# A two-layer attention and mixture-of-experts kernel: shared experts moved out of the first stage, projections a slot earlier, output products a slot later

## The chip, the cores and the metric

One core of one Trainium2 chip runs the whole kernel. The core has five engines that this text names by their short names: PE (matrix products), ACT (activations), DVE (vector work), POOL (here: small vector work and the issue of indirect DMAs) and SP (here: the issue of plain DMAs). The metric is the device time of one launch in microseconds (us); lower is better. Three runs of the kernel before took 793.33, 795.72 and 801.68 us, a median of 795.72.

## The reference, cut to what matters

2048 tokens of 256 values, all in float32, go through four steps, each added to the tokens:

```python
x = x + L0_xattn(layernorm(x), ctx, ctx, Wq, Wk, Wv, Wo)      # 8 heads, over sequences of 64 tokens
x = x + L0_ffn(layernorm(x), ...)                             # 16 experts, top 2, and a shared expert
x = x + L1_xattn(layernorm(x), ctx, mask)                     # masked attention over ctx
x = x + L1_ffn(layernorm(x), ...)                             # 32 experts, top 6, and a shared expert
...
# L0_ffn (T tokens, E = 16, inner width 176; the shared expert has inner width 352)
probs = softmax(xt @ gate_w.T); topw, topi = top_k(probs, 2)
y = sum over e of cw[:, e] * ((silu(xt @ W1.T + B1) * (xt @ W3.T + B3)) @ W2.T + B2)
z = (silu(xt @ sw1.T + sb1) * (xt @ sw3.T + sb3)) @ sw2.T + sb2
return y + z
# L1_ffn (E = 32, inner width 96; shared inner width 192, no biases): sigmoid scores, top 6, weights
# divided by their sum, routed + (silu(x @ sg) * (x @ su)) @ sd
```

The shared expert of a layer needs only the normed tokens of that layer (and, as this kernel folds the biases of the routed experts into it, layer 0's routing weights). Its result is only added to x. In layer 0 it has to be there before layer 1's attention normalizes x; in layer 1 before the output is stored.

## The kernel before, in words

The tokens form 16 tiles of 128. `program` runs five stages one after another with a barrier (`m.phase.end()`) between them: `attend_heads` (layer 0's attention, its routing and its shared expert), `experts` (layer 0's 16 routed experts), `attend_masked` (layer 1's attention, its routing and its shared expert), `experts` (layer 1's 32), and `finish` (adds the six results of each token and the shared expert's, and stores). The tokens stay in `m.x` on the chip throughout.

In a stage every engine runs its own list in the order in which it is written: `each_slot(step, ...)` calls `step(i)` once per slot, and `step(i)` holds that engine's work for several tiles, each in another phase of its way. Engines wait for each other by semaphores alone; an engine that waits holds up all that stands behind it in its list. No planner reorders anything: where a call stands in a `step` is its place in the program.

Stage 1, slot i, on PE: transpose the normed rows of tile i-3 (`turn_input`, L432), transpose the probabilities of tile i-1 (L636), project queries, keys and values of tile i (L646 and its neighbours), logits, the product with the values of tile i-1 (`attend`, L666), the shared expert's output product of tile i-4 (L678), scores of tile i (L687), the ranks of the routing (L480 to L482), the shared expert's input products of tile i-3 (L697), a transpose of its routing weights (L704), and the attention's output product of tile i-1 (`output`, L711). What leads to `output` is a chain over three engines: `attend` on PE, a reciprocal and a division on DVE (L888, L894), a subtraction on POOL (L842).

Stage 3, slot i, on PE: transposes, attention of tile i-1 (L1304) and scores of tile i (L1310), logits of i-2, shared input products of tile i-3 (L1331), its output product of i-4, ranks. ACT copies the shared expert's result to `m.z`. POOL issues six indirect DMAs per tile (L514, `router_pool_send`) that write each token's row to the lists of its six experts; they need the slots that DVE works out last in its step. In stage 1 there are two of these per tile.

`finish`: SP loads the six results of each tile, POOL adds `m.z` (L1580), DVE adds six to three, to two, to one and to x (L1589, L1592, L1593, L1596), ACT's queue stores.

## Time and profile before

| what | value |
|---|---|
| median of three runs | 795.72 us (793.33 to 801.68) |
| the profiled execution | 792.95 us, of which its span 791.1 us and 1.85 us around it |
| mean granted clock of PE in the span | 0.878 of full |
| PE busy | 597.2 us, 75% of the span |
| DVE busy | 439.0 us, 55% |
| POOL busy | 362.3 us, 46% |
| ACT busy | 309.8 us, 39% |
| stage 1 | about 7 to 200 us |
| layer 0's experts | about 205 to 343 us |
| stage 3 | about 349 to 523 us |
| layer 1's experts | about 523 to 745 us |
| finish | 746 to 789 us |

Each share is a mean over stages with different limits. A row of a timeline gives the start in us from the span's start, the duration, the engine, the line, the operation with output and input, how many were joined (x24), and in brackets the idle time of the engine before it with what ended that. The profile writes PEclk in tenths of the full clock; a 1.00 in a table of windows is the full clock of 2.4 GHz, and the lower of the two levels is half of it.

### The profile page before, as it was taken

What the parts mean: (1) busy time and instruction counts of PE and PEld (TensorE: products, weight loads), DVE (VectorE), ACT (ScalarE), POOL (GpSimd) and SP (SyncE); (2) the same over time, 40 slices, a digit from 0 to 9 for tenths busy, and PEclk for the clock granted to TensorE, in tenths of its full rate; (3) what the DMA queues carried; (4) which work ended last, traced back from release to release, by engine and by line L of the source; (5) the groups of instructions that cost most, each with busy time, mean ns of one, the idle gap of its engine ahead of it and who ended that gap; (6) DMA issues with size and microseconds to landing.
All of it is one profiled execution on the core that took longest, in us unless ns stands there. A gap on an engine that the chain in (4) does not pass through costs nothing. (4 is left out here: it accounts for less than half of the span.)

```text
span 791.1 us, 16343 instructions
## 1 busy us (share of the span) xinstructions
PE 597.2 (75%) x3754; PEld 505.4 (64%) x3755; DVE 439.0 (55%) x1609; ACT 309.8 (39%) x948; POOL 362.3 (46%) x411
## 2 busy tenths in 40 slices
PE   1799999975599898917878766538779999999200
PEld 1588888865377676715766655437668888898100
DVE  3477777753244443436668665205446666666298
ACT  2677777732244343414344342113233333444000
POOL 4133444340033333422877787505446666666640
PEclk9899999996699999965789898659999999999655
DMA  6644444410475321025766673237766666343397
GB/s 149 185 113 119 121 129 116 173 39 23 101 191 139 94 68 25 29 84 146 259 211 218 226 244 121 105 88 219 210 191 180 184 184 188 88 122 87 109 355 305
DMA packets 104741, 117.44 MB, mean 148 GB/s; under 512 B 41501, under 2 KB 90460, under 8 KB 104546
## 3 DMA queue, kind: packets, MB, share of 16 engines
q1 hardware_dynamic: 87490, 76.95, 35.0%
q0 software_dynamic: 14592, 37.30, 13.1%
q10 hardware_dynamic: 2592, 2.41, 0.9%
q8 instruction: 28, 0.46, 0.3%
q14 instruction: 39, 0.32, 0.1%
HBM read 69.29 MB, written 53.58 MB: 155 GB/s over the span
## 5 line engine op out<-in xcount | busy, mean ns | idle before, releaser
L1217 POOL DMA_INDIRECT results<-moe_y,moe_place_and_weight x176 | 172.5, 980 | 213.4 <-ACT moe_y L1147 107.0
L1090 PE MATMUL bank<-w_in,moe_rowsT 128*128 x704 | 173.7, 369 | 0.0
L514 POOL DMA_INDIRECT lists<-route_rows,route_slots x128 | 126.5, 988 | 91.0 <-DVE route_slots L496 60.6
L1090 PEld LDWEIGHTS bank<-w_in,moe_rowsT 128*128 128x128 f32 x704 | 129.5, 194 | 20.3 <-issue 1.2
L1104 PE MATMUL banks<-w_out,moe_hiddenT 96*128 (+1 forms) x448 | 129.1, 388 | 6.0 <-DVE moe_hiddenT L1180 5.9
L1083 PE MATMUL bank<-ident,moe_rows 128*128 128x128 f32 x352 | 70.8, 284 | 40.1 <-DMA moe_rows<-lists 33.7
L1130 ACT ACTIVATE moe_rowsT<-bank 128x256 f32<-128x256 f32 x176 | 66.8, 380 | 58.8 <-PE bank L1083 58.2
L1083 PEld LDWEIGHTS bank<-ident,moe_rows 128*128 128x128 f32 x352 | 48.5, 144 | 63.0 <-DMA moe_rows<-lists 37.0
L1104 PEld LDWEIGHTS banks<-w_out,moe_hiddenT 96*128 96x128 f32 (+1 forms) x448 | 71.9, 192 | 12.2 <-issue 8.5
L1175 DVE TENSOR_TENSOR moe_hidden<-bank,moe_silu 128x96 f32<-128x96 f32 x128 | 33.0, 258 | 76.6 <-ACT moe_silu L1140 73.3
L1140 ACT ACTIVATE moe_silu<-bank 128x96 f32<-128x96 f32 x128 | 32.1, 251 | 106.4 <-PE bank L1090 106.4
L1180 DVE COPY moe_hiddenT<-bank 96x128 f32<-96x128 f32 (+1 forms) x176 | 55.5, 315 | 25.8 <-PE bank L1097 16.8
L1187 DVE TENSOR_SCALAR moe_y<-banks,moe_place_and_weight 128x256 f32<-128x256 f32 x128 | 61.9, 484 | 10.3 <-PE banks L1104 6.8
L1097 PE MATMUL bank<-ident,moe_hidden 128*96 128x128 f32 (+1 forms) x224 | 53.6, 274 | 0.5 <-DVE moe_hidden L1175 0.4
L1169 DVE TENSOR_TENSOR moe_gate_up<-bank,bias_in 128x352 f32<-128x352 f32 x48 | 25.1, 524 | 51.3 <-PE bank L1090 51.2
L369 POOL TENSOR_TENSOR norm_rstd<-norm_var_eps,mhalf 128x2 f32<-128x2 f32 x37 | 26.4, 715 | 51.1 <-DVE norm_var_eps L359 50.7
L697 PE MATMUL banks<-route_hT,sw_in 128*128 128x128 f32 (+1 forms) x384 | 48.4, 285 | 1.6 <-DVE x_all L915 1.6
L697 PEld LDWEIGHTS banks<-route_hT,sw_in 128*128 128x128 f32 (+1 forms) x384 | 45.4, 189 | 1.8 <-issue 1.8
L1140 ACT ACTIVATE moe_silu<-moe_gate_up 128x176 f32<-128x176 f32 x48 | 16.8, 349 | 72.1 <-DVE moe_gate_up L1169 70.7
L1331 PEld LDWEIGHTS banks<-route_hT,sw_in 128*96 128x96 f32 x256 | 38.2, 201 | 1.8
L1331 PE MATMUL banks<-route_hT,sw_in 128*96 128x128 f32 x256 | 39.2, 319 | 0.0
L1403 ACT ACTIVATE masked_shared_tanh<-banks 96x256 f32<-96x256 f32 x16 | 6.1, 380 | 77.9 <-PE banks L1331 77.9
(175 smaller groups left out, 1038.2 us busy)
## 6 DMA issues: line engine op xcount, KB each, us to landing
moe_rows<-lists SPq DMA_DIRECT2D x176, 128.0 KB
finish_results<-results SPq DMA_DIRECT2D x16, 768.0 KB
w_in<-in_wgu SPq DMA_DIRECT2D x16, 384.0 KB, 4.0
w_in<-in_w SPq DMA_DIRECT2D x16, 352.0 KB
lists<-zrow SPq DMA_DIRECT2D x32, 160.0 KB
masked_results<-results SPq DMA_DIRECT2D x16, 256.0 KB
w_out<-in_wd SPq DMA_DIRECT2D x16, 192.0 KB, 4.8
w_out<-in_w SPq DMA_DIRECT2D x16, 176.0 KB
```

What stands on the lines that cost most here:

```text
L514: pool.indirect_dma_start(m.lists[r.l.n][:, :], bass.IndirectOffsetOnAxis(ap=r.slot[:, t % 2, k:k + 1], axis=0), r.pay[:, t % ROWS, :], No ...
L697: last = mm(bank[0:fs, c * P:(c + 1) * P], m.sw_in[0][:, d, half * l.fs + f0:half * l.fs + f0 + fs], r.hT[:, t % 2, d, :], start=(d == 0), ...
L1083: last = nc.tensor.transpose(xT_ps[k % 2][:, c * P:(c + 1) * P], rows[:, k, c * P:(c + 1) * P], m.ident[:, :])
L1090: last = mm(gu_ps[k % 2][:, 0:2 * f], xT[:, k % 2, c, :], m.w_in[:, c, bass.ds(e * (2 * f), 2 * f)], start=(c == 0), stop=(c == DC - 1))
L1097: last = nc.tensor.transpose(hT_ps[k % 2][0:fc, c * P:(c + 1) * P], hid[:, k % 2, c * fc:(c + 1) * fc], m.ident[:, :])
L1104: last = mm(y_ps[k % 2][:, 0:D], hT[:, k % 2, c, :], w_out[:, c, bass.ds(e * D, D)], start=(c == 0), stop=(c == kc - 1))
L1130: nc.scalar.activation(xT[:, k % 2, :, :], xT_ps[k % 2][:, 0:D].rearrange("p (c n) -> p c n", c=DC), ACT.Copy).then_inc(s_xT, 1)
L1140: nc.scalar.activation(sil[:, k % 2, :], src, ACT.Silu).then_inc(s_sil, 1)
L1180: v.tensor_copy(hT[:, k % 2, :, :], hT_ps[k % 2][0:fc, 0:kc * P].rearrange("p (c n) -> p c n", c=kc)).then_inc(s_hT, 1)
L1187: v.tensor_scalar(y[:, k, :], y_ps[k % 2][:, 0:D], at[:, k, 1:2], None, ALU.mult).then_inc(s_y, 1)
L1217: pool.indirect_dma_start(m.res[l.n][:, :], bass.IndirectOffsetOnAxis(ap=at[:, k, 0:1].bitcast(U32), axis=0), y[:, k, :], None, bounds_che ...
L1331: last = mm(part[:, c, :], m.sw_in[1][:, d, first:first + fs], r.hT[:, t % 2, d, :], start=(d == 0), stop=(d == DC - 1))
```

## The change

What it does:

- **Stage 1's slots.** The shared expert is taken out of them. PE's order in a slot becomes: `output` of tile i-2, `turn_input` of i-3, probabilities of i-1, logits of i-3, projections of queries and keys of tile i+1, scores of tile i, projection of values of i+1, ranks, `attend` of i-1. The norm of the queries runs three tiles ahead (`q_lead` 3), token loads four deep. POOL copies the routing weights of each tile to `m.cw0`, and the transposed normed rows of all tiles are kept in `m.turned`. ACT's exponentials are written in place of the scores.
- **Layer 0's shared expert** runs at two other places: six tiles (`EARLY`) in the last four steps of stage 1, two per step with two pairs of banks, and ten tiles (`FirstShared` "late_shared") in stage 3, one per slot, with one pair of banks: input products of tile i+1 at the end of PE's step i, its six activations last in ACT's step i, its products on DVE (`first_dve_hidden`) after `norm_shift` of step i+1 and ahead of the routing's places and slots, its output product in PE's step after that, and the addition to x on DVE.
- **Layer 1's shared expert** runs for seven tiles (`OWN`) in stage 3, in slots 10 to 16, added to x by DVE from the product's bank; `m.z` is gone. The other nine run in `finish` on PE, ACT and DVE; POOL's 16 additions there are gone, and stores lag by two tiles.
- In `experts` the silu is written into the buffer of the gates. The count and the tables of the routing are split in two parts.

In the rows that follow, names are the program's tiles and the numbers of the lines are those of the kernel concerned.

PE in stage 1, one slot of the kernel before, from the second half of `attend` of tile i-1 on:

```order
L666 MATMUL bank<-vB,probsT 64x66 x8
L678 MATMUL banks_7<-sw_out,shared_hidden 128x128 x6
L687 MATMUL bank<-kB,qT 64x256 x4
L480 MATMUL bank<-route_chosen,upper 128x16
L481 MATMUL bank<-list_base,ones 128x16
L482 MATMUL bank<-route_chosen_before,ones 128x16
L697 MATMUL banks_7<-route_hT,sw_in 128x128 x8
L697 MATMUL banks_7<-route_hT,sw_in 96x128 x4
L704 MATMUL bank<-ident,route_rows 17x128
L711 MATMUL bank<-q_less_attended,w_attention 128x256
```

and one slot of the changed kernel, from the `attend` of the slot before on:

```order
L768 MATMUL bank<-vB,probsT 64x66 x8
L785 MATMUL banks_7<-q_less_attended,w_attention 128x256
L442 MATMUL bank<-ident,route_rows 128x128 x2
L738 MATMUL bank<-ident,scores_then_probs 128x128 x4
L455 MATMUL banks_7<-gate,turned_rows 128x16 x2
L748 MATMUL bank<-w_attention,norm_queries 128x128
...
L778 MATMUL bank<-kB,qT 64x256 x4
L754 MATMUL bank<-context,w_attention 128x256
L489 MATMUL banks_7<-route_chosen,upper 128x16
```

The shared expert's rows (L678, L697, L704) are gone, and the output product (L711, now L785), which stood at the slot's end behind all of these, now follows `attend` directly in the list.

ACT in stage 3 of the changed kernel, from the end of one step to the middle of the next:

```order
L391 ACTIVATE route_rows<-x_all,norm_shift,norm_rstd 128x256
L654 ACTIVATE masked_first_shared_tanh<-banks_7,sbias 128x128
L655 ACTIVATE masked_first_shared_gates<-banks_7,sbias 128x128
...
L654 ACTIVATE masked_first_shared_tanh<-banks_7,sbias 96x128
L655 ACTIVATE masked_first_shared_gates<-banks_7,sbias 96x128
L1448 ACTIVATE masked_probsT<-bank 128x128
L1448 ACTIVATE masked_qkT<-bank 128x512
L449 ACTIVATE turned_rows<-bank 128x256
```

The six activations of the shared tile stand ahead of the copy of the transposed probabilities (`masked_probsT`), which the attention product of the same slot reads.

PE in stage 3 of the changed kernel, one slot:

```order
L618 MATMUL banks_7<-turned_rows,sw_in 128x128 x8
L618 MATMUL banks_7<-turned_rows,sw_in 96x128 x4
L1362 MATMUL bank<-ident,masked_probs 128x128
...
L1383 MATMUL bank<-masked_context,masked_probsT 128x256
L1389 MATMUL bank<-masked_qkT 128x128 x2
L455 MATMUL bank<-gate,turned_rows 128x32 x2
L627 MATMUL bank<-ident,weights_of_tokens 17x128
L636 MATMUL bank<-sw_out,masked_first_shared_hidden 128x256 x3
L489 MATMUL bank<-route_chosen,upper 128x32
```

The input products of the next shared tile (L618) are the last of a slot, ahead of the transpose of the probabilities and of the attention product (L1383) of the next.

The diff, cut to what these points touch:

```diff
+def first_pe_in(nc, pe, m, sh, j):
+    gates, ups = sh.banks[j % len(sh.banks)]
+    wait_reuse(pe, sh.s_hid, j, len(sh.banks), 3)
+    for c, (f0, fs) in enumerate(l.shared):
+        for half, bank in ((0, gates), (1, ups)):
+            for d in range(DC):
+                last = nc.tensor.matmul(bank[0:fs, c * P:(c + 1) * P], ..., m.turned[:, t, d * P:(d + 1) * P], ...)
+    last.then_inc(sh.s_gu, 1)
...
+def first_act_gates(nc, act, m, sh, j):
+    act.wait_ge(sh.s_gu, j + 1)
+    wait_reuse(act, sh.s_hid, j, 2, 3)
...
+def first_dve_hidden(nc, dve, m, sh, j):
+    dve.wait_ge(sh.s_tanh, j + 1)
...
+EARLY, OWN = 6, 7
...
 # attend_heads, PE's step
+                    if past:
+                        output(i - 2)
...
+                    if ahead:
+                        project_qk(i + 1)
+                    if now:
+                        scores(i)
+                    if ahead:
+                        project_v(i + 1)
...
-                    if added:
-                        shared_out(i - 4)
...
-                        shared_in(i - 3)
-                        turn_weights(i - 3)
-                    if before:
-                        output(i - 1)
...
 # attend_masked, PE
                 def attend(t):
                     pe.wait_ge(s_pT_sb, t + 1)
                     wait_reuse(pe, s_x, t, 1)
+                    if sh.exists(t - 1):
+                        pe.wait_ge(sh.s_added, t)
...
+                    if sh.exists(i + 1):
+                        first_pe_in(nc, pe, m, sh, i + 1)
+                    if shared:
+                        shared_in(i - lag)
...
 # attend_masked, DVE's step
                     if before:
                         drop_masked(t1)
+                    if sh.exists(t2):
+                        first_dve_add(nc, dve, m, sh, t2)
...
                     norm_shift(nc, dve, n, i)
+                    if sh.exists(i):
+                        first_dve_hidden(nc, dve, m, sh, i)
                     if routed:
                         router_dve_places(nc, dve, m, r, t2)
...
+                v.memset(sh.tanh[:, :, :, :], 0.0)
+                v.memset(sh.biased[:, :, :, :], 0.0).then_inc(s_zeroed, 1)
...
 # finish, DVE
+                    if t + 2 < len(late):
+                        shared_hidden(t + 2)
+                    if t < len(late):
+                        add_shared(t)
```

## Rows read from the trace of the kernel before

**Rows 1.** The page's clock line: tenths of the full clock in 40 slices.

```profile
PEclk9899999996699999965789898659999999999655
```

**Rows 2.** Windows: length, busy us per engine (count), PE's clock, DMA share, GB/s.

```profile
28.00:38.00 10.00, 6.79 (x53) 4.30 (x49) 6.22 (x20) 6.30 (x15) 2.16 (x3) 1.00 0.40 128
108.00:118.00 10.00, 9.99 (x93) 8.62 (x93) 7.13 (x32) 7.88 (x26) 4.23 (x6) 1.00 0.45 130
178.00:200.00 22.00, 12.44 (x63) 10.75 (x62) 7.57 (x41) 3.96 (x16) 1.95 (x3) 0.66 0.06 20
380.00:510.00 130.00, 97.09 (x559) 83.07 (x557) 81.25 (x399) 43.81 (x145) 98.80 (x105) 0.83 0.59 199
```

**Rows 3.** Timeline, PE and DVE in one slot of stage 1, columns as described above.

```profile
109.31 2.90 PE L697 MATMUL banks<-route_hT,sw_in 128*128 128x128 f32 x24
...
112.79 0.42 DVE L899 TENSOR_TENSOR x_all<-bank,x_all 128x256 f32<-128x256 f32 x1 [1.38 <-PE bank L711]
...
116.13 1.60 PE L678 MATMUL banks<-sw_out,shared_hidden 128*128 128x128 f32 x12
...
118.77 0.47 PE L697 MATMUL banks<-route_hT,sw_in 128*128 128x128 f32 x2
```

**Rows 4.** Timeline, stage 1's first slots: projection of tile 1, end of attend, output product.

```profile
22.94 0.64 PE L646 MATMUL bank<-w_attention,norm_queries 128*128 128x128 f32 x2
...
26.85 0.43 PE L666 MATMUL bank<-vB,probsT 128*64 128x66 f32 x2
...
28.92 0.70 PE L711 MATMUL bank<-q_less_attended,w_attention 128*128 128x256 f32 x2 [0.41 <-POOL q_less_attended L842]
```

**Rows 5.** One line's instructions: the row maxima that follow each tile's scores.

```profile
L877 DVE TENSOR_REDUCE neg_row_max<-bank x16: 682/684/692, 19.9 to 157.0; 128x8 f32<-128x512 f32 x16
```

**Rows 6.** Timeline, the end of stage 1, with the last shared tiles.

```profile
184.14 4.90 PE L697 MATMUL banks<-route_hT,sw_in 128*128 128x128 f32 x24 [0.54 <-DVE x_all L915]
...
189.47 0.37 ACT L757 ACTIVATE shared_tanh<-banks,sbias 128x128 f32<-128x128 f32 x1
...
191.14 0.56 DVE L903 SCALAR_TENSOR_TENSOR shared_tanh<-shared_tanh,shared_gates 128x384 f32<-128x384 f32 x1 [6.51 <-ACT shared_gates L758]
191.81 0.86 DVE L909 SCALAR_TENSOR_TENSOR shared_hidden<-banks,sbias,shared_tanh 128x128 f32<-128x128 f32 x3
...
199.85 0.15 DVE L569 SCALAR_TENSOR_TENSOR tab<-route_tiles,list 1x16 int32<-1x16 f32 x1
```

**Rows 7.** Timeline, POOL in stage 3: first send, first sends of tiles 7 and 8.

```profile
373.30 1.04 POOL L514 DMA_INDIRECT lists<-route_rows,route_slots  x1 [3.13 <-DVE route_slots L496]
...
433.37 1.13 POOL L514 DMA_INDIRECT lists<-route_rows,route_slots  x1 [0.30 <-issue]
...
441.82 1.07 POOL L514 DMA_INDIRECT lists<-route_rows,route_slots  x1 [0.30 <-issue]
```

**Rows 8.** Timeline, stage 3: the shift of tile 1's norm, and one slot's attention and routing.

```profile
358.87 0.15 DVE L376 SCALAR_TENSOR_TENSOR norm_shift<-norm_mean_var,norm_rstd 128x2 f32<-128x2 f32 x1
...
431.85 0.26 ACT L1360 ACTIVATE masked_probsT<-bank 128x128 f32<-128x128 f32 x1
...
432.27 0.60 PE L1304 MATMUL bank<-masked_context,masked_probsT 128*128 128x256 f32 x2
...
434.04 0.47 DVE L1477 SCALAR_TENSOR_TENSOR x_all<-bank,masked_recip,x_all 128x256 f32<-128x256 f32 x1
...
436.80 0.21 DVE L472 TENSOR_SCALAR route_chosen<-route_logits_left 128x32 bf16<-128x32 f32 x1
```

**Rows 9.** The page's group of layer 1's shared input products (16 per tile).

```profile
L1331 PE MATMUL banks<-route_hT,sw_in 128*96 128x128 f32 x256 | 39.2, 319 | 0.0
```

**Rows 10.** Finish: one line's instructions, and two late ones in the timeline.

```profile
L1589 DVE TENSOR_TENSOR finish_sums<-finish_results x16: 951/953/1474, 750.4 to 786.7; 128x768 f32<-128x768 f32 x16
...
784.61 0.95 DVE L1589 TENSOR_TENSOR finish_sums<-finish_results 128x768 f32<-128x768 f32 x1
...
786.73 0.95 DVE L1589 TENSOR_TENSOR finish_sums<-finish_results 128x768 f32<-128x768 f32 x1
```

More of the change, by code:

```diff
@@ L190, in program @@
             m.phase.end()
-        with nc.sbuf_tensor("shared_out", [P, NT, D], F32) as m.z:
-            attend_masked(nc, m, a)
-            m.phase.end()
-            experts(nc, m, LAYERS[1])
-            m.phase.end()
-            finish(nc, m, out)
+        attend_masked(nc, m, a)
+        m.phase.end()
+        experts(nc, m, LAYERS[1])
+        m.phase.end()
+        finish(nc, m, out)
 def small_loads(m, a):
@@ L420, in weights_row, with hT @@
         return self.pay[:, t % ROWS, D + 1:self.l.row:2]
+    def hT(self, t, c):
+        return self.turned[:, t, c * P:(c + 1) * P]
 def router_wait_sent(eng, r, t):
@@ new lines, in first_pe_in @@
+def first_pe_in(nc, pe, m, sh, j):
+    l, t = LAYERS[0], sh.tile(j)
+    gates, ups = sh.banks[j % len(sh.banks)]
[3 more added lines that the diff above has]
+            for d in range(DC):
+                last = nc.tensor.matmul(bank[0:fs, c * P:(c + 1) * P], m.sw_in[0][:, d, half * l.fs + f0:half * l.fs + f0 + fs],
+                                        m.turned[:, t, d * P:(d + 1) * P], start=(d == 0), stop=(d == DC - 1))
+    last.then_inc(sh.s_gu, 1)
@@ new lines, in first_pe_weights, with first_pe_out @@
+def first_pe_weights(nc, pe, m, sh, j):
+    if j > 0:
+        pe.wait_ge(sh.s_added, j)
+    nc.tensor.transpose(sh.cwT_ps, m.cw0[:, sh.tile(j), :], m.ident[:, :]).then_inc(sh.s_cwT_ps, 1)
+def first_pe_out(nc, pe, m, sh, j):
+    pe.wait_ge(sh.s_hid, (j + 1) * 3)
+    pe.wait_ge(sh.s_cwT, j + 1)
+    for c, (f0, fs) in enumerate(LAYERS[0].shared):
+        rows = fs + 17 if c == 2 else fs
+        last = nc.tensor.matmul(sh.out_ps, sh.hidden[0:rows, j % 2, c, :], m.sw_out[0][0:rows, c, :], start=(c == 0), stop=(c == 2))
+    last.then_inc(sh.s_out, 1)
@@ L668, in attend @@
                     last.then_inc(s_o, 1)
-                def shared_out(t):
-                    pe.wait_ge(s_hid, (t + 1) * 3)
-                    pe.wait_ge(s_cwT, t + 1)
-                    wait_reuse(pe, s_added, t, 1)
-                    for half in range(2):
-                        cols = slice(half * P, half * P + P)
-                        for c, (f0, fs) in enumerate(l.shared):
-                            rows = fs + 17 if c == 2 else fs
-                            last = mm(out[:, half, :], hidden[0:rows, t % 2, c, :], m.sw_out[0][0:rows, c, cols], start=(c == 0), stop=(c == 2))
-                    last.then_inc(s_out, 1)
                 def scores(t):
@@ L1330, in shared_in @@
                                 first = half * l.fs + c * fs
[L1331 removed]
+                                last = mm(part[:, c, :], m.sw_in[1][:, d, first:first + fs], r.hT(t, d), start=(d == 0), stop=(d == DC - 1))
                     last.then_inc(s_gu, 1)
                 def step(i):
[L1335 removed]
+                    now, before, routed, shared, added = exists(i, NT), exists(i - 1, NT), exists(i - 2, NT), exists(i - lag, OWN), exists(i - lag - 2, OWN)
                     if before:
```

425 lines of the change are left out of this document (253 added, 172 removed).

## The prediction, as recorded before the result was known

> **What bounds the kernel now.** I read the page's clock line first, then windows in each stage, then the timeline of one slot in each. The clock line [rows 1] shows PE at nearly full clock in the first stage's slots and lower at its end and in the third stage, where slices go between 6 and 9. The windows [rows 2] say what limits each place. From 108 to 118 us, in the middle of stage 1, PE is busy 9.99 of 10.00 us at a clock of 1.00: these slots are bound by PE. From 178 to 200 us, stage 1's last tiles, PE is busy 12.4 of 22 us and the clock is 0.66: a chain over the engines decides there. From 380 to 510 us, stage 3, POOL is busy 98.8 of 130 us, and its sends run with 0.30 us of issue between them; the first sends of tiles 7 and 8 lie 441.82 - 433.37 = 8.45 us apart [rows 7]. So stage 3 goes at POOL's pace, and PE, ACT and DVE have room there, but in pieces.
>
> The change takes work out of the PE-bound stage and puts it in the tail of that stage, in the POOL-bound stage and in the finish. What counts is how the moved work hangs together in its new places.
>
> **Stage 1, the slots.** A slot takes 118.77 - 109.31 = 9.46 us [rows 3]. The shared expert's input products (2.90) and output products (1.60) leave: 4.50 us. PE keeps 9.46 - 4.50 = 4.96 us. But the new order puts `output` of tile i-2 at once behind `attend` of the same tile, and PE waits for the chain between them: `attend` ended at 26.85 + 0.43 = 27.28 and the product began at 28.92 [rows 4], 1.64 us over DVE and POOL. Nothing on PE's list lies between, so a slot is 4.96 + 1.64 = 6.60 us at full clock. At half clock the products stretch as the input products do, 4.90 us [rows 6] against 2.90 [rows 3], by 1.69: 4.96 x 1.69 + 1.64 = 10.0 us. The clock with such gaps is not certain: from 28 to 38 us PE was idle a third of the time at 1.00, in stage 3 it had 0.83 [rows 2], which is (1 - 0.83) / 0.5 = 34% of the time at half. I take a quarter at half: 6.6 + 0.25 x 3.4 = 7.5 us. The row maxima run from 19.9 to 157.0 [rows 5]; 12 of these slots carry the shared expert. Gain: 12 x (9.46 - 7.5) = 23 us, between 34 (all full) and a loss of 6 (all half).
>
> POOL gets one more small copy per tile, and the second of its two sends now stands between the norm and the subtraction; a send is about 1 us [rows 7]. I cost this at nothing: the rows it sends were ready in DVE's step before, so POOL does it while PE computes. Without that cover the 1.64 us would grow by about 1 us per slot (12 us, inside the range). Fill: the first scores now stand behind tile 1's projections, which began at 22.94 [rows 4], 3.0 us after the first row maximum [rows 5]. Token loads are deeper and the second context goes out behind more loads on SP. I take +2.5 us, between 0 and 5.
>
> **Stage 1, the tail.** Before, it took from the last row maximum at 157.0 [rows 5] to the last table at 200.0 [rows 6]: 43 us. Now it holds six shared tiles, and routing legs between them. At full clock: the last slot 6.6; six times in and out, 6 x (2.90 + 1.60) = 27.0; the activations that PE waits for, from the first at 189.47 to DVE's start at 191.14, 1.67 us [rows 6], five times exposed, 8.4; five copies of turned weights, of which the nearest is the copy with its hand-over, 432.27 - 431.85 = 0.42 [rows 8], 2.1; two routing legs of about 3.0 (residual to choice in stage 3, 434.04 to 437.01 [rows 8]), 6. Sum 50 us. At half clock each tile's products take 3.0 us more, 18 in all. This place had a clock of 0.66 before, 68% at half, so +12: 62 us. The tail costs 62 - 43 = +19 us, between +7 and +25. Stage 1 together: -23 + 2.5 + 19 = -1.5 us.
>
> **Stage 3.** The shared tile of layer 0 is not filling: it closes a loop. There is one pair of banks, so the input products of tile i+1 wait for DVE's hidden of tile i. That stands on DVE behind the attention result of tile i-1, which waits for PE's `attend`, which waits for ACT's copy of the turned probabilities, which stands behind the six activations of shared tile i, which wait for the input products of tile i. One turn per slot:
> input products 2.90 [rows 3]; activations 1.67 [rows 6]; copy and hand-over 0.42; `attend` 0.60; DVE from the residual to the choice 436.80 + 0.21 - 434.04 = 2.97 [rows 8]; the new addition to x 0.42 (as L899, [rows 3]); the shift 0.15 [rows 8]; hidden from 191.14 to 191.81 + 0.86, 1.53 [rows 6]. Sum 10.7 us, against POOL's 8.45. At half clock input products take 2.0 and `attend` about 0.45 more: 13.1 us. With 34% at half as in this stage now: 11.5 us.
>
> The start: the second input products follow DVE's step of tile 0, whose shift stood at 358.87 + 0.15 [rows 8]; add two memsets of 128x768 (nearest: one 128x256 operation is 0.42; 1.5 together, between 0.8 and 2.5), activations 1.67 and hidden 1.53: 363.7. Eight turns later, the tenth shared tile's input products start at 363.7 + 8 x 11.5 = 455.7. One more turn of 10.7 and some 3 us for places, weights and slots, and the sends of tile 7 begin at 469.4 instead of 433.37 [rows 7]: +36 us. From there the sends go at POOL's 8.45 again, since layer 1's seven shared tiles have input products of 39.2 / 16 = 2.45 us [rows 9] and one activation. So +36, between +29 (all full, 10.7) and +51 (all half). The cover that I count as nothing here is POOL's: were the loop under 8.45, almost nothing would be left but the start.
>
> **Finish.** Two shared tiles' input products stand ahead of DVE's first sum: 2 x 2.45 [rows 9] from 746 us, then silu and two products, about 753.4 instead of 750.4 [rows 10]: +3. Nine additions of 0.42 and seven more hidden products of about 0.47 (the residual with its bank [rows 8]) go into DVE's list: +7. POOL's 16 additions go: the sums' first to last start took 36.3 us for 15 tiles, at the late pace of 786.73 - 784.61 = 2.12 it is 31.8 [rows 10]; -4.5. Together +5.5, between +2 and +12. The silu in place in `experts` keeps its waits: nothing.
>
> **The sum**, on the profiled execution of 792.95 us: -1.5 + 36 + 5.5 = +40, 833 us. That execution is 2.8 us below the median of the three runs; I add nothing for it.
>
> **A rule of the skill.** The trace shows full clock with PE idle a third from 28 to 38 us and lower clocks in stage 3 [rows 2]. The Trainium skill, "TensorE: Matmul & The Clock Gate", section "A second HAM failure mode: psum-queue depth-cycling", says that short idle times between groups of products can make the clock go back and forth between its levels. By that, the wait in every new slot of stage 1 would cost the slots their full clock, and rival C below would be nearer; the window from 28 to 38 us speaks against it.
>
> **Rivals.**
> A, the clock stays full. Stage 1 gains 34, fill 2.5, tail +7; the loop still takes 10.7, +29; finish +5. 792.95 - 34 + 2.5 + 7 + 29 + 5.5 = 803 us. For it: 108 to 118 and 28 to 38 us at 1.00. Against: 0.83 and 0.66 in the places where the work goes. Chance 0.16.
> B, faster: the loop is shorter than POOL's pace, because parts of DVE's 2.97 us run before the attention result comes (statistics and choice of other tiles). It decides at 8.45 us per turn: 2.2 of the 10.7 would have to go. Then stage 3 loses its start only, about 5, and with it PE's gaps are small: 792.95 - 34 + 2.5 + 7 + 5 + 5.5 = 779 us. Against: the choice stands behind the residual in DVE's list. Chance 0.12.
> C, half clock through slots, tail and loop: +6 + 5 + 25 + 51 + 7 = +94, 887 us; two thirds of that way, which I hold for the more likely form, about 868. For it: 0.66 where PE waits most. Chance 0.10.
> The forecast, mixed clock with the loop in place of POOL's pace, has 0.62.
>
> **Numbers.** The time is the forecast's, 833. Its own unknown costs (slots, tail, loop) reach to 805 and 860; the range takes in A and the lower part of C, and leaves B out: 800 to 865. A measurement of this kernel cannot tell less than about 1%, 8 us, from no change. Faster by more: B, 0.12. Within 1%: half of A and a little of the forecast's low end, 0.12. Slower: 0.76.
>
> **What would show it.** Row maxima in stage 1 about 7.5 us apart instead of 9.46; from the last row maximum to the last table about 62 us instead of 43; in stage 3 input products of the shared tile 10.7 to 13 us apart, with ACT's copy of the probabilities behind the activations, PE's `attend` waiting for it and DVE for `attend`; POOL idle between groups of six sends until the tenth tile, then 8.45 us apart; DVE's first sum in finish about 7 us after the stage starts. I am wrong if the sends of stage 3 keep 8.45 us from the start (B), or if the clock of the slots falls to half (C).

## The result and the profile of the changed kernel

The changed kernel takes 830.77 us (median of 4 runs, 828.62 to 833.83) against 798.65 us before in the same comparison: a ratio of 1.0427 with a 95% interval of 1.0378 to 1.0476, slower. The forecast was 833 us and slower. The profiled execution took 828.62 us, its span 826.9 us.

The page of the changed kernel, its span and the engines' busy times and shares, and the clock line in the same 40 slices as [rows 1]:

```profile
span 826.9 us, 16078 instructions
...
PE 613.8 (74%) x3658; PEld 512.1 (62%) x3659; DVE 449.6 (54%) x1622; ACT 313.6 (38%) x932; POOL 351.5 (43%) x411
...
PEclk9989899688999999779889787759999999999695
```

Every engine has a smaller share of the span than before, by 1 to 3 points: most of the 36 us more are waits. The clock line now has an 8 in the third and the fifth slice, in the first stage's slots, where [rows 1] has 9s.

Where the time went, from marks that are the same in both traces (first PE row of layer 0's experts, first DVE row of stage 3, first PE row of layer 1's experts, first load of finish, end of the span):

| part | before, us | after, us | difference |
|---|---|---|---|
| stage 1 (to layer 0's experts) | 206.9 | 204.9 | -2.0 |
| layer 0's experts (to stage 3) | 142.3 | 141.8 | -0.5 |
| stage 3 (to layer 1's experts) | 176.4 | 210.2 | +33.8 |
| layer 1's experts (to finish) | 220.5 | 221.3 | +0.8 |
| finish | 45.1 | 48.7 | +3.7 |
| sum | 791.1 | 826.9 | +35.8 |

**Stage 1, a slot.** Timeline of PE in the changed kernel, the slot that answers to [rows 3]: `attend`, then `output` with its wait, then the rest to the next `attend`:

```profile
102.24 0.97 PE L768 MATMUL bank<-vB,probsT 128*64 128x66 f32 x16
104.94 0.70 PE L785 MATMUL banks<-q_less_attended,w_attention 128*128 128x256 f32 x2 [1.73 <-POOL q_less_attended L922]
...
106.33 0.62 PE L455 MATMUL banks<-gate,turned_rows 128*128 128x16 f32 x4
...
107.87 1.09 PE L778 MATMUL bank<-kB,qT 128*64 128x256 f32 x8
...
109.58 0.97 PE L768 MATMUL bank<-vB,probsT 128*64 128x66 f32 x16
```

`attend` ends at 103.21; the output product begins at 104.94 and had waited 1.73 us for POOL's subtraction. That is the gap of [rows 4]. It and 5.6 us of products make this slot 7.34 us long, from 102.24 to 109.58.

The line of row maxima, which answers to [rows 5], and the windows over the slots and the tail of stage 1 (columns as in [rows 2]):

```profile
L962 DVE TENSOR_REDUCE neg_row_max<-bank x16: 666/692/692, 26.2 to 138.8; 128x8 f32<-128x512 f32 x16
```

```profile
45.00:139.00 94.00, 73.28 (x583) 56.22 (x581) 70.04 (x295) 70.81 (x189) 46.96 (x67) 0.91 0.48 150
139.00:205.00 66.00, 42.10 (x259) 36.38 (x259) 25.48 (x110) 16.36 (x56) 12.88 (x18) 0.78 0.07 24
```

The fourth maximum is at 44.7 us (43.5 before), the last at 138.8 (157.0 before): 94.1 us for twelve slots, 7.84 each, instead of 113.5. They are not alike: seven last 6.5 to 7.3 us, four 8.2 to 8.9 and one 9.7, and the clock over them is 0.91, where it was 1.00. The tail gives it back: from the last maximum to layer 0's experts it took 49.9 us before and takes 66.1 now.

**Stage 3, one turn.** Timeline of PE, ACT and DVE for one turn of a late tile, at full clock, answering to [rows 8]:

```profile
381.14 2.92 PE L618 MATMUL banks<-turned_rows,sw_in 128*128 128x128 f32 x24 [1.27 <-DVE sked_first_shared_hidden L668]
...
384.11 0.37 ACT L654 ACTIVATE masked_first_shared_tanh<-banks,sbias 128x128 f32<-128x128 f32 x1 [3.28 <-PE banks L618]
...
385.62 0.29 ACT L1448 ACTIVATE masked_probsT<-bank 128x128 f32<-128x128 f32 x1
...
385.96 0.70 PE L1383 MATMUL bank<-masked_context,masked_probsT 128*128 128x256 f32 x2 [1.13 <-ACT masked_probsT L1448]
...
386.77 0.48 DVE L1563 SCALAR_TENSOR_TENSOR x_all<-bank,masked_recip,x_all 128x256 f32<-128x256 f32 x1 [2.69 <-PE bank L1383]
...
389.55 0.18 DVE L481 TENSOR_SCALAR route_chosen<-route_logits_left 128x32 bf16<-128x32 f32 x1
...
389.71 0.55 DVE L664 SCALAR_TENSOR_TENSOR masked_first_shared_tanh<-masked_first_shared_tanh,asked_first_shared_gates 128x384 f32<-128x384 f32 x1
...
390.38 0.86 DVE L668 SCALAR_TENSOR_TENSOR sked_first_shared_hidden<-banks,sbias,masked_first_shared_tanh 128x128 f32<-128x128 f32 x3
...
391.29 0.94 PE L618 MATMUL banks<-turned_rows,sw_in 128*128 128x128 f32 x6 [1.27 <-DVE sked_first_shared_hidden L668]
```

These rows follow one another without a pause: input products to 384.06, activations from 384.11, the copy of the probabilities behind them at 385.62, `attend` 385.96 (it waited 1.13 us for that copy), DVE's residual 386.77 (it waited 2.69 us for `attend`), from there DVE's own list without a gap to the choice and the hidden, and the next input products at 391.29. A turn takes 10.15 us. Over the eight turns from the second input products (359.5) to the last (446.8) the mean is 10.9; the longest, with input products at half clock, takes 12.7 (401.8 to 414.5).

### The profile page after: what moved, and what is told of

It is laid out like the page before. It is cut to its first block and busy times, and to the rows that moved or that the text cites. A ratio compares the mean times of both kernels' runs of the same rounds, so it can differ in the third digit from the quotient of the medians.

```text
span 826.9 us, 16078 instructions
## 1 busy us (share of the span) xinstructions
PE 613.8 (74%) x3658; PEld 512.1 (62%) x3659; DVE 449.6 (54%) x1622; ACT 313.6 (38%) x932; POOL 351.5 (43%) x411
## 5 line engine op out<-in xcount | busy, mean ns | idle before, releaser
L1164 PE MATMUL bank<-w_in,moe_rowsT 128*128 x704 | 173.4, 369 | 0.0
L1249 DVE TENSOR_TENSOR moe_hidden<-bank,moe_gate_up 128x96 f32<-128x96 f32 x128 | 33.0, 258 | 83.9 <-ACT moe_gate_up L1214 78.8
L1214 ACT ACTIVATE moe_gate_up<-bank 128x96 f32<-128x96 f32 x128 | 32.1, 251 | 107.3 <-PE bank L1164 107.2
L1261 DVE TENSOR_SCALAR moe_y<-banks,moe_place_and_weight 128x256 f32<-128x256 f32 x128 | 61.8, 483 | 11.5 <-PE banks L1178 8.2
L377 POOL TENSOR_TENSOR norm_rstd<-norm_var_eps,mhalf 128x2 f32<-128x2 f32 x39 | 28.2, 723 | 89.0 <-DVE norm_var_eps L367 88.4
L618 PE MATMUL banks<-turned_rows,sw_in 128*128 128x128 f32 (+1 forms) x240 | 37.7, 328 | 23.0 <-DVE asked_first_shared_gates L1646 11.6
L618 PEld LDWEIGHTS banks<-turned_rows,sw_in 128*128 128x128 f32 (+1 forms) x240 | 35.4, 229 | 24.8 <-DVE sked_first_shared_hidden L668 12.8
L1214 ACT ACTIVATE moe_gate_up<-moe_gate_up 128x176 f32<-128x176 f32 x48 | 16.8, 349 | 72.2 <-DVE moe_gate_up L1243 72.2
L1563 DVE SCALAR_TENSOR_TENSOR x_all<-bank,masked_recip,x_all 128x256 f32<-128x256 f32 x16 | 7.7, 484 | 55.1 <-PE bank L1383 55.1
L352 DVE BATCH_NORM_STATS2 norm_stats<-x_all 128x6 f32<-128x256 f32 x64 | 27.0, 422 | 8.1 <-DMA x_all<-in_x 6.9
L748 PE MATMUL bank<-w_attention,norm_queries 128*128 128x128 f32 x64 | 16.6, 349 | 19.6 <-ACT norm_queries L391 13.9
```

The lines of the kernel that those rows point to most:

```text
L618: last = nc.tensor.matmul(bank[0:fs, c * P:(c + 1) * P], m.sw_in[0][:, d, half * l.fs + f0:half * l.fs + f0 + fs], m.turned[:, t, d * P:(d ...
L1164: last = mm(gu_ps[k % 2][:, 0:2 * f], xT[:, k % 2, c, :], m.w_in[:, c, bass.ds(e * (2 * f), 2 * f)], start=(c == 0), stop=(c == DC - 1))
L1214: nc.scalar.activation(sil[:, k % 2, :], src, ACT.Silu).then_inc(s_sil, 1)
L1249: v.tensor_tensor(hid[:, k % 2, :], up, sil[:, k % 2, :], ALU.mult).then_inc(s_hid, 1)
L1261: v.tensor_scalar(y[:, k, :], y_ps[k % 2][:, 0:D], at[:, k, 1:2], None, ALU.mult).then_inc(s_y, 1)
```

## The experiments

Each run is told by its ratio to the kernel before on the same chip, and by the part of its trace that the change touches. The changed kernel is at 1.0427, and stage 3 from its first DVE row to the end of its last send takes 193.8 us (160.4 before).

### What sets a slot of stage 3

**e1_gates_later** moves ACT's activations behind the copies of the next step, and touches nothing else:

```diff
 # attend_masked, ACT's step
                     if routed:
                         router_act_hT(nc, act, r, i - 2)
+                    if exists(i - 1 - lag, OWN):
+                        shared_gates(i - 1 - lag)
+                    if sh.exists(i):
+                        first_act_gates(nc, act, m, sh, i)
...
-                    if shared:
-                        shared_gates(i - lag)
-                    if sh.exists(i + 1):
-                        first_act_gates(nc, act, m, sh, i + 1)
```

> Stage 3 alone is changed: ACT's activations of a shared tile stand behind the three copies of the next step instead of ahead of them. Loop theory (one turn of input products, activations, copy, attend, DVE's chain, hidden sets the slot): the activations, 1.67 us, then run beside attend and DVE's chain; about 1.1 us less per turn for 9 turns of layer 0's tiles and 0.4 us for 7 of layer 1's, so the shared input products come 9.0 us apart at full clock instead of 10.15 and the whole is 10 to 14 us faster than the changed kernel (about 818 us). Amount theory (PE, ACT and DVE simply have more to do, at a partly lower clock): the same work in another order, within 3 us of 831.

Measured: 818.76 us, ratio 1.0291 (1.0205 to 1.0377); stage 3 took 176.8 us, 17 less than in the changed kernel. One turn in its timeline:

```profile
419.49 0.28 ACT L1448 ACTIVATE masked_probsT<-bank 128x128 f32<-128x128 f32 x1 [3.39 <-PE bank L1362]
...
419.95 0.60 PE L1383 MATMUL bank<-masked_context,masked_probsT 128*128 128x256 f32 x2
...
420.65 0.48 DVE L1563 SCALAR_TENSOR_TENSOR x_all<-bank,masked_recip,x_all 128x256 f32<-128x256 f32 x1 [1.30 <-PE bank L1383]
420.69 0.37 ACT L654 ACTIVATE masked_first_shared_tanh<-banks,sbias 128x128 f32<-128x128 f32 x1
...
424.26 0.86 DVE L668 SCALAR_TENSOR_TENSOR sked_first_shared_hidden<-banks,sbias,masked_first_shared_tanh 128x128 f32<-128x128 f32 x3
...
425.18 2.92 PE L618 MATMUL banks<-turned_rows,sw_in 128*128 128x128 f32 x24 [0.82 <-DVE sked_first_shared_hidden L668]
...
428.25 0.28 ACT L1448 ACTIVATE masked_probsT<-bank 128x128 f32<-128x128 f32 x1 [3.39 <-PE bank L1362]
```

The copy at 419.49 is no longer behind the activations (420.69), and these run while DVE does the residual. The turn from copy to copy is 8.76 us, a little above the 8.45 between POOL's sends in [rows 7]. The same instructions in another order took 17 us off the stage: the amount of work does not set it. Not all of it is the order: the eight turns at 1.39 us less make 11 us, and two turns of the changed kernel with input products at half clock (13.07 and 11.97 us from `attend` to `attend`) have no like in this trace, which makes another 4.7.

**e2_gates_twice** issues each activation of the late tiles a second time, into a spare buffer:

```diff
 def first_act_gates(nc, act, m, sh, j, spare=None):
...
         gate = gates[0:fs, c * P:(c + 1) * P]
+        if spare is not None:
+            nc.scalar.activation(spare[0:fs, j % 2, 0, c, :], gate, ACT.Tanh, ...)
+            nc.scalar.activation(spare[0:fs, j % 2, 1, c, :], gate, ACT.Identity, ...)
```

> In stage 3 each of the ten shared tiles' six activations is issued twice (the first set into a buffer nobody reads). Loop theory: the doubled 1.6 us lie on every turn, 10 turns, +14 to +17 us on the changed kernel (about 846). If POOL's sends set the pace, or if ACT's time is covered by other engines: +0 to +3 us.

Measured: 852.84 us, ratio 1.0731 (1.0645 to 1.0817); stage 3 took 211.0 us, +17.2. A turn at full clock took 11.7 us, 1.5 more than 10.15, and six more activations, which start 0.25 us apart, are 1.5 us: they lie on the turn in full. Later turns, with input products of up to 4.76 us at half clock, took up to 13.5. ACT is busy for under half of this stage, and still its time is paid one to one. Nine turns at 1.5 are 13.5 us; the rest of the 17.2 goes with the lower clock (0.81 over the turns, 0.90 in the changed kernel). The whole is 24 us above the changed kernel by the ratios, more than was expected; in the trace the 7 us beyond stage 3's lie in other stages, 3.6 of them in the first.

**e3_loop_opened** takes DVE's chain out of the turn by putting hidden first in DVE's step and the input products behind the logits on PE:

```diff
 # attend_masked, DVE's step
+                    if sh.exists(i):
+                        first_dve_hidden(nc, dve, m, sh, i)
+                    if shared:
+                        silu(t3)
+                        shared_hidden(t3)
...
 # attend_masked, PE's step
                     if routed:
                         logits(i - 2)
+                    if sh.exists(i + 1):
+                        first_pe_in(nc, pe, m, sh, i + 1)
+                    if shared:
+                        if i == lag:
+                            pe.wait_ge(sh.s_hid, 3 * lag)
+                        shared_in(i - lag)
```

> Stage 3 alone is changed, with the same instructions: DVE makes the shared tile's hidden first in its step, ahead of what waits for attend, and PE has the next tile's input products right behind the logits instead of behind the ranks; likewise for layer 1's tiles. Loop theory: the turn no longer holds DVE's chain of about 3 us and the choice; slots fall to 8.5 to 9.3 us, POOL's pace or PE's sum, 1 to 2.4 us less per slot for 16 slots, the whole 16 to 30 us faster than the changed kernel (800 to 815). Amount theory: within 3 us of 831.

Measured: 841.48 us, ratio 1.0598 (1.0514 to 1.0682), slower than the changed kernel; stage 3 took 202.7 us. The expectation missed for layer 0's turns and held for layer 1's slots. One turn of layer 0's:

```profile
403.10 1.19 PE L1383 MATMUL bank<-masked_context,masked_probsT 128*128 128x256 f32 x2 [3.65 <-DVE x_all L676]
...
405.65 4.49 PE L618 MATMUL banks<-turned_rows,sw_in 128*128 128x128 f32 x24
...
410.29 0.26 ACT L644 ACTIVATE sked_first_shared_hidden<-bank 17x128 f32<-17x128 f32 x1 [9.22 <-PE bank L627]
...
412.21 0.35 ACT L654 ACTIVATE masked_first_shared_tanh<-banks,sbias 128x128 f32<-128x128 f32 x1
...
414.52 0.86 DVE L668 SCALAR_TENSOR_TENSOR sked_first_shared_hidden<-banks,sbias,masked_first_shared_tanh 128x128 f32<-128x128 f32 x3
...
416.19 0.41 DVE L676 TENSOR_TENSOR x_all<-bank,x_all 128x256 f32<-128x256 f32 x1
...
416.75 0.77 PE L1383 MATMUL bank<-masked_context,masked_probsT 128*128 128x256 f32 x1 [3.65 <-DVE x_all L676]
```

The order closed another turn, of 13.65 us: in the program `attend` waits for the addition to x of the tile before (3.65 us on PE), which reads the other half of its bank; that addition now stands behind hidden, hidden behind the activations, these on ACT behind the copy of the routing weights (which had waited 9.22 us), and that on PE behind the input products. PE ran at half clock in it (4.49 instead of 2.9 us). Layer 1's seven slots have no such addition in their way, and went at 7.8 us on average instead of 9.8.

**f1_both_loops** takes what held: layer 0's activations as in e1, and layer 1's products, silu and hidden as in e3.

```diff
 # attend_masked, ACT's step
+                    if sh.exists(i):
+                        first_act_gates(nc, act, m, sh, i)
...
 # attend_masked, DVE's step
+                    if shared:
+                        silu(t3)
+                        shared_hidden(t3)
...
 # attend_masked, PE's step, behind logits
+                    if shared:
+                        if i == lag:
+                            pe.wait_ge(sh.s_hid, 3 * lag)
+                        shared_in(i - lag)
```

> Stage 3 alone is changed: layer 0's activations behind the copies as in e1_gates_later, and for layer 1's seven shared tiles the input products right behind the logits, with silu and hidden first in DVE's step, as in e3_loop_opened, where those slots ran at 8.2 us. Loop theory: layer 0's turns 8.8 us as in e1, layer 1's slots 8.2 to 8.5 instead of 9.7, seven of them: stage 3 from its first DVE row to the last send 166 to 170 us (176.8 in e1, 193.8 in the changed kernel); the whole about 809 us. If it is layer 1's extra work and not its place that slows these slots: as e1, about 818.

Measured: 808.58 us, ratio 1.0158 (1.0091 to 1.0224); stage 3 took 173.4 us, a little more than expected, with two turns of 10.4 us near its start, one of them with input products at half clock (4.56 us). From the tenth `attend`, where layer 1's slots begin, to the end of the last send it took 73.8 us in f1, 80.3 in e1 and 80.8 in the changed kernel. So layer 1's slots too were set by a turn of their own, in the changed kernel this one (timeline of PE, ACT and DVE):

```profile
480.09 0.60 PE L1383 MATMUL bank<-masked_context,masked_probsT 128*128 128x256 f32 x2
...
480.81 0.48 DVE L1563 SCALAR_TENSOR_TENSOR x_all<-bank,masked_recip,x_all 128x256 f32<-128x256 f32 x1 [3.45 <-PE bank L1383]
...
483.58 0.18 DVE L481 TENSOR_SCALAR route_chosen<-route_logits_left 128x32 bf16<-128x32 f32 x1
...
485.14 0.41 DVE L1593 TENSOR_TENSOR masked_shared_hidden<-masked_shared_tanh,banks 96x256 f32<-96x256 f32 x1
...
485.60 2.91 PE L1410 MATMUL banks<-turned_rows,sw_in 128*96 128x128 f32 x16 [1.55 <-DVE masked_shared_hidden L1593]
...
488.55 0.38 ACT L1491 ACTIVATE masked_shared_tanh<-banks 96x256 f32<-96x256 f32 x1 [3.54 <-PE banks L1410]
...
488.83 0.26 ACT L1448 ACTIVATE masked_probsT<-bank 128x128 f32<-128x128 f32 x1
...
489.80 0.65 PE L1383 MATMUL bank<-masked_context,masked_probsT 128*128 128x256 f32 x2
```

The input products (485.60) wait for the hidden of the tile before, which DVE makes late in its step, and the copy of the probabilities (488.83) stands behind their activation: 9.7 us from `attend` to `attend`.

**f4_no_late** leaves layer 0's ten tiles out of stage 3:

```diff
-        sh = FirstShared(nc, m, "late_shared", list(range(EARLY, NT)), ...)
+        sh = FirstShared(nc, m, "late_shared", [], ...)
-        lag = len(sh.tiles)
+        lag = NT - EARLY
```

> The changed kernel without layer 0's ten shared tiles in stage 3 (left out, so ten tiles lack them); layer 1's seven stay in slots 10 to 16. Loop theory: the first ten slots go at POOL's pace of 8.45 us and start some 5 to 10 us earlier, layer 1's slots stay at 9.7: stage 3 from its first DVE row to the last send 163 to 170 us instead of 193.8, and the whole 24 to 30 us faster than the changed kernel. If the split of POOL's sends or the lower clock sets the slots: above 180 us.

Measured: 804.09 us, ratio 1.0068 (1.0020 to 1.0115); stage 3 took 162.8 us. The ten tiles cost 31.0 us, 3.1 each. The first ten slots settled at 8.3 us, with POOL's sends 0.30 us of issue apart; layer 1's stayed at 8.4 to 11.4.

### The tail of stage 1

**f3_no_early** leaves out the six tiles of the tail:

```diff
-        sh = FirstShared(nc, m, "early_shared", list(range(EARLY)), ...)
+        sh = FirstShared(nc, m, "early_shared", [], ...)
```

> The changed kernel without the six shared tiles in stage 1's tail (they are left out, so six tiles' outputs lack layer 0's shared expert). By the sum of the prediction the tiles take 6 x 4.5 of products, 10.5 of activations and copies and some 12 for the lower clock, 49 us: from the last row maximum to layer 0's experts 17 to 30 us instead of 66. If routing legs and table work set the tail: above 45 us.

Measured: 807.60 us (two runs), ratio 1.0133 (1.0034 to 1.0233); the tail took 34.4 us, at a clock of 0.54. The tiles cost 66.1 - 34.4 = 31.7 us, 5.3 each. That is between both expectations: the tiles are paid for, but less than the sum's 49. That part of their products runs while the routing's legs wait is a likely reason, and not shown by itself.

**f2_both_early4** is f1 with two of layer 0's tiles moved from the tail to stage 3, and two of layer 1's from there to finish:

```diff
-EARLY, OWN = 6, 7
+EARLY, OWN = 4, 5
```

> f1_both_loops with EARLY 4 and OWN 5: two of layer 0's tiles less in stage 1's tail, two more in stage 3, two of layer 1's more in finish. If the tail is paid in full and stage 3's slots are held by POOL's pace of 8.45 us: the tail 10 to 13 us shorter, stage 3 1 us longer, finish 1 to 2 us longer, the whole 8 to 11 us below f1 (about 800). If the tail is set by the routing legs and not by the shared tiles: within 3 us of f1.

Measured: 803.04 us, ratio 1.0060 (1.0014 to 1.0105). The tail took 53.5 us, 12.6 less than in the changed kernel; stage 3 171.1, no more than in f1, but with as many shared tiles as there, since two of layer 1's left it. What a tile of layer 0 costs in stage 3 shows against f4: with one a turn takes 8.76 us, without 8.30, so 0.46 each once the stage runs, against 5.3 in the tail (f3). On top comes the stage's start: its first attention result stands at 17.9 us, in f4 at 13.5.

**g1_one_later** is f2 with layer 0's tiles in stage 3 one slot later throughout, and OWN 4:

```diff
                     if sh.exists(i + 1):
-                        first_pe_in(nc, pe, m, sh, i + 1)
...
+                    if sh.exists(i):
+                        first_pe_in(nc, pe, m, sh, i)
...
 # and likewise activations i - 1, hidden i - 1, output i - 2, addition i - 3
+        lag = len(sh.tiles) + 1
```

> f2_both_early4 with layer 0's shared tiles in stage 3 one slot later throughout (and OWN 4), so that the first attention result of the stage no longer stands behind two tiles' input products at half clock. From stage 3's first DVE row to the first send it was 24.1 us before the change and 33.6 in f2. Fill theory: the first result comes 5 us earlier (12 to 13 us after the stage's start instead of 17.8), the stage ends 4 to 7 us earlier, the whole 3 to 6 us below f2 (about 798). If the loop sets the start as well as the pace: within 2 us of f2.

Measured: 806.03 us, ratio 1.0115 (1.0050 to 1.0179), not faster than f2. The first attention result came 15.7 us after the stage's start instead of 17.8, and the first send at 33.0 instead of 33.6: the fill theory fell. The second result came 9.9 us behind the first, and what was won was lost again.

### The clock in stage 1's slots

**e4_output_later** puts the output product behind the logits, so that products fill PE's gap:

```diff
 # attend_heads, PE's step
-                    if past:
-                        output(i - 2)
...
                     if routed:
                         logits(i - 3)
+                    if past:
+                        output(i - 2)
```

> Stage 1 alone is changed: the output product of tile i-2 stands behind the logits of its slot, not first. Gap theory (PE waits 1.6 to 1.7 us per slot for the chain attend, division, subtraction): turn of the inputs, probabilities and logits, 1.6 us, fill the gap; slots fall from 7.25 us at full clock towards 6.4, where ACT's own list (about 6.4 us per slot) holds them, and the rows at 8.9 us go with the lower clock; the whole 6 to 14 us faster than the changed kernel. If ACT or the waits for its copies already set the slot: within 2 us.

Measured: 849.02 us, ratio 1.0698 (1.0609 to 1.0787), slower than the changed kernel, against the expectation; the twelve slots took 8.77 us each instead of 7.84, and the clock over them was 0.89. The timeline of PE in one slot shows why:

```profile
110.32 0.97 PE L768 MATMUL bank<-vB,probsT 128*64 128x66 f32 x16
112.38 0.44 PE L442 MATMUL bank<-ident,route_rows 128*128 128x128 f32 x2 [1.09 <-ACT route_rows L391]
...
115.09 0.62 PE L455 MATMUL banks<-gate,turned_rows 128*128 128x16 f32 x4 [1.53 <-ACT turned_rows L449]
115.56 0.68 PE L785 MATMUL banks<-q_less_attended,w_attention 128*128 128x256 f32 x2
```

Now the turn of the inputs waits 1.09 us for ACT's norm and the logits 1.53 us for ACT's copy, and only then comes the output product, with DVE's residual and all behind it. In the changed kernel these waits pass while PE waits for the subtraction. The gap was a cover for ACT's.

**g2_gap_filled** leaves the order as it is and puts work that nobody reads into the gap:

```diff
                 def output(t):
+                    wait_reuse(pe, s_x1, t, 1)
+                    for c in range(8):
+                        nc.tensor.transpose(m.pair[:, 0, 2 * P + (c % 2) * P:3 * P + (c % 2) * P], m.ident[:, :], m.ident[:, :])
                     pe.wait_ge(s_z, t + 1)
```

> The changed kernel with eight transposes of the identity put ahead of each of stage 1's output products, in the gap in which PE waits for the subtraction; their result is read by nothing. Clock theory: the slots of 8.8 and 10.2 us among those of 7.2 are slots at the lower level, and what lowers it is PE's gap; with the gap mostly filled all slots stay at 7.2 to 7.4 and the clock of the slots at 1.00 instead of 0.91, 5 to 9 us faster than the changed kernel. If the gap does not decide the clock, or other waits do: slots as before or longer (the transposes take 1.0 us at full and 2.0 at half clock, the gap is 1.6), 0 to 6 us slower.

Measured: 821.05 us, ratio 1.0293 (1.0229 to 1.0357), some 10 us under the changed kernel. The slots from the fifth to the fourteenth take 7.2 to 7.3 us each. The window over its slots, and PE's timeline at one output product:

```profile
45.00:132.00 87.00, 78.66 (x682) 61.22 (x682) 70.54 (x298) 70.94 (x190) 46.61 (x66) 1.00 0.52 160
```

```profile
105.59 0.97 PE L768 MATMUL bank<-vB,probsT 128*64 128x66 f32 x16
106.49 1.09 PE L785 MATMUL banks<-ident 128*128 128x128 f32 x8
108.19 0.70 PE L788 MATMUL banks<-q_less_attended,w_attention 128*128 128x256 f32 x2 [0.60 <-POOL q_less_attended L925]
```

Clock 1.00 where the changed kernel has 0.91. The output product still waits for POOL (0.60 us of the gap are left), so the transposes cost nothing, and the slot's length is what the chain makes it: the 8.2 to 9.7 us of other slots went with the lower clock level. One trace would be little for this, as the clock of the same slots differs from run to run: in the nine traces that have them without the transposes (the changed kernel, e1 to e3, f1 to f4 and g1) the twelve slots take 91.3 to 101.4 us at a clock of 0.83 to 0.94; in the three with the transposes (g2, g3, h1) they take 86.5 us at 1.00. Of the 10 us, 7.6 come from the slots and 5.3 from the tail behind them (60.8 us at a clock of 0.90 instead of 66.1 at 0.78), less some 2 at the stage's start.

**g3_one_later_filled** is g1 with these transposes:

```diff
                 def output(t):
+                    wait_reuse(pe, s_x1, t, 1)
+                    for c in range(8):
+                        nc.tensor.transpose(...)
                     pe.wait_ge(s_z, t + 1)
```

> g1_one_later with the transposes of g2_gap_filled. If both hold: 8 to 14 us below f2, 790 to 795, at or a little under the kernel before. If only the fill holds: as g1.

Measured: 786.37 us, ratio 0.9873 (0.9822 to 0.9923): faster than the kernel before and than the changed one. Against g1 (1.0115) the transposes are worth 2.4% here, some 19 us. The traces show half of that: the slots take 86.5 us instead of 91.3, and the tail, which starts from full clock, 48.6 us at a clock of 0.90 instead of 53.5 at 0.75. g1's trace is of its fastest execution (798.15 us); where the slower ones lost the rest is not shown.

**h1_tail_filled** puts eight more ahead of each turn of the weights in the tail:

```diff
                     if sh.exists(j - 2):
+                        fill(8)
                         first_pe_weights(nc, pe, m, sh, j - 2)
```

> g3_one_later_filled with eight more such transposes ahead of each turn of the weights in stage 1's tail, where PE waits 1 to 2 us for ACT and the clock was 0.90 (132 to 181 us). Clock theory: the products at half clock in the tail (2.4 to 2.8 us instead of 1.5, 3.7 instead of 2.8) go to full, some 3 us in all, and the tail from the last row maximum to layer 0's experts takes 45 to 47 us instead of 48.6. If the transposes lie on the path, as far as their 1 us is longer than the wait: 1 to 4 us longer.

Measured: 789.78 us, ratio 0.9879 (0.9834 to 0.9923), the same as g3; the tail took 51.8 us, its clock 0.87. Its parts differ. Windows from the first added transposes to the last routing leg and from there to PE's last product, first in g3, then in h1:

```profile
149.10:166.10 17.00, 11.27 (x72) 9.95 (x72) 5.29 (x24) 5.06 (x18) 3.39 (x5) 0.90 0.07 26
166.10:173.90 7.80, 6.02 (x22) 3.42 (x22) 5.14 (x29) 0.53 (x2) 2.24 (x3) 0.78 0.10 39
```

```profile
149.90:165.90 16.00, 11.46 (x88) 10.31 (x89) 5.36 (x24) 5.08 (x18) 3.46 (x5) 1.00 0.08 28
165.90:176.30 10.40, 8.93 (x38) 6.02 (x38) 5.32 (x29) 0.53 (x2) 2.24 (x3) 0.67 0.08 31
```

In the first window the transposes went with full clock (1.00 instead of 0.90) and 1.0 us less; in the second the clock was lower (0.67 instead of 0.78) and it took 2.6 us more. Another 1.6 us were lost ahead of the first of them, from the last row maximum on (18.2 us at 0.91 instead of 16.6 at 1.00), which the edit does not touch. So over the whole tail they brought nothing here; why the clock was lower ahead of them and behind them is open.

## Why the prediction held, and where its steps missed

- **The mechanism held.** It named stage 3's turn (input products, activations, copy, `attend`, DVE's chain, hidden) as what takes POOL's place; the timeline shows these rows end to end, and e1 shortens and e2 lengthens a full-clock turn by what they move on it. Forecast +36 for stage 3, measured +33.8.
- **The turn was mis-sized by 0.5 us.** It was put at 10.7 at full clock; it takes 10.15. The addition to x (0.42) is not on it: DVE makes it while it waits for `attend` (idle 2.69 us). The mean with half-clock turns was put at 11.5; it is 10.9.
- **The step on layer 1's slots failed.** They were to go at POOL's 8.45 again. They go at 9.8, by a second turn that the prediction did not look for; f1 opens it. The two misses go against each other, and that the stage's total came so near was luck: up to the first send of tile 7 the changed kernel loses 26.8 us against 36 forecast, and from there on 6.6 against none. The row of [rows 7] at 433.37 that was read as tile 7's first send is tile 6's last, which moves the sum by 1.4 us. Tile 7's first send, in the kernel before and in the changed one:

```profile
434.80 0.96 POOL L514 DMA_INDIRECT lists<-route_rows,route_slots  x1 [0.30 <-issue]
```

```profile
459.16 0.96 POOL L523 DMA_INDIRECT lists<-route_rows,route_slots  x1 [0.65 <-issue]
```

- **Stage 1's slots.** Forecast 7.5 us and a gain of 23, measured 7.84 and 19.4. At full clock a slot takes 7.2 instead of 6.6: products take 5.5 us of it and not 4.96, since the durations of 2.90 and 1.60 overlap with what follows them, and the gap is 1.73. The time at half clock was less than the quarter assumed: a clock of 0.91 is 18%. The size is in part chance: over the nine traces named under g2 the same slots would give a gain of 12.1 to 22.2 us. POOL's second send, costed at nothing, does cost nothing: POOL is done with it and waits 2.08 us for DVE's division before it subtracts.
- **Fill and tail.** The fill costs 1.2 us by the fourth slot, against 2.5. The tail costs 16.2 against 19; f3 shows that its sum was too high for the tiles (49 against 31.7) and too low for what is under them (13 against 34).
- **Finish.** +3.7 against +5.5. A tile takes 2.78 us while layer 1's tiles are added, the sum had 3.0. Two lines of its timeline, answering to [rows 10]:

```profile
796.56 0.95 DVE L1731 TENSOR_TENSOR finish_sums<-finish_results 128x768 f32<-128x768 f32 x1
...
799.34 0.95 DVE L1731 TENSOR_TENSOR finish_sums<-finish_results 128x768 f32<-128x768 f32 x1
```

- **The clock.** Rival C put slots, tail and loop at half clock, and the prediction tied its part for the slots to the gaps. Slots at half clock, in part or in whole, did come (8.2 to 9.7 us; one trace of e1, with the same first stage, has three of 10.2 in a row), and g2 ties them to the gap. "TensorE: Matmul & The Clock Gate" in the Trainium skill, section "A second HAM failure mode: psum-queue depth-cycling", says that short idle times between groups of products can make the clock go back and forth. The slots of this case agree, but in size they are far from C: between all slots at full clock and all at half the prediction had 40 us, and g2's slots are 7.6 us shorter than the changed kernel's, about a fifth. The argument against it, the full clock in the window from 28 to 38 us in [rows 2], was weak: that window came early in the stage, and other slots with idle time did lose the clock.
- **Rival B**, the turn hidden under POOL, is what e1 and f1 come near to by order alone (8.76 us per turn), with no instruction less.
- **The total.** That 833 lies so near to 830.77 is partly luck too. The +40 were added to 792.95, an execution 5.7 us below the median of the kernel before in this comparison; the change itself was +35.8 between the traces.

Counted by the runs: the 12 slots give back 19.4 us and the old tail 15.5 (49.9 - 34.4); the tiles cost 31.7 in the new tail and 31.0 in stage 3; that is +27.8. What is left of stage 3 (2.8), the fill (1.2), the finish (3.7) and the experts (0.3) make it +35.8.

## What to carry to other kernels

Taking work out of a stage returns only what lies between its old bound and the next one: here 1.6 us per tile of 4.5 us of products (2.2 at full clock), because a chain over three engines then set the slot. Before work goes to a stage with room, walk one turn of it across all the engines, with each wait for a single buffer, and add the durations; a sum above the old pace is paid in every slot, however idle the engines look. Where it is just above, order on one engine may be enough: the position of six activations was worth 1.4 us of every turn, and 17 us of the stage in its trace.

## What the runs showed of the hardware that was not expected

Products that nobody reads made the kernel faster: eight transposes (1.09 us) in a wait of 1.7 us per slot held the granted clock of the slots at 1.00 in all three traces that have them, instead of 0.83 to 0.94 in nine without, and took some 10 us off (g2), slots and tail together. In the tail, where PE waits 1 to 2 us between groups as well, the same transposes gave no gain over the whole (0.87 against 0.90, h1 and g3): one part of it went at full clock with them, another lower than without. What tells the two apart is open.
